# Attention scores of a metaformer block as fp32 products of 32 rows per head, four heads on four row strips of TensorE

## The diff under test

The selection table, its load, the low parts of keys and queries and the stacks are gone. The projection's weights are laid out with 32 columns per head (12 used), so that a projection of 128 output rows gives four heads at once, in their places; the window rows stand behind the 12 rows of each head. ScalarE copies the keys and one group's queries out of PSUM as fp32, VectorE the other group's. Scores are plain fp32 products of 32 rows, four heads on four row strips. Each head has a bank of its own (0 to 7) for both forms of the scores. The maxima run in four pairs one behind the other, minus the maximum is apart from scores_b, the exponentials of the last four heads are taken by chunk over two banks, and the scaling of xo is split between ScalarE and GpSimd.

```diff
-GROW = GHEADS * D
-LOW_ROW, WIN_ROW = 64, GROW
-COMPACT = LOW_ROW + GROW
-PARTS = 3
-MASK_ROW = PARTS * D
+HROW = P // GHEADS
+MASK_ROW = D
...
-        kq_part = sb("kq_part", [COMPACT, GROUPS, 2, TOK], F32R)
-        kq_st = sb("kq_st", [P, PAIRS, 2, TOK], F32R)
+        k_rows, q_rows = [sb(f"{n}_rows", [P, GROUPS, TOK]) for n in "kq"]
...
-        XT, POOLED, COARSE, VPROJ = (4, 5), 1, 6, 7
-        KQ, STACK = (2, 3), (4, 5, 2, 3)
-        SCORE_A, SCORE_B, PV = (0, 1, 4, 5, 2, 3, 2, 3), (0, 1, 4, 5, 0, 1, 2, 3), (7, 4)
+        XT, POOLED, COARSE, VPROJ = (0, 1), 2, 6, 7
+        KQ = (4, 5)
+        REP, PV, ZMAP = 0, (1, 2), 3
...
+            pool.wait_ge(xo_scaled, 1)
+            nc.gpsimd.tensor_tensor(xo_diag[:, :, :], xo_own[:, :, :], own_head.unsqueeze(2).to_broadcast([P, HEADS, D]),
+                                    ALU.mult).then_inc(xo_done, 1)
...
-            def rounded(g):
-                act.wait_ge(kq_psum, g + 1)
-                nc.scalar.activation(kq_part[:, g, :, :], bank(KQ[g])[0:COMPACT, :].rearrange("p (n k) -> p n k", n=2), ACT.Copy).then_inc(kq_hi, 1)
-
-            def stacked(t):
-                act.wait_ge(stack_psum, t + 1)
-                nc.scalar.activation(kq_st[:, t, :, :], bank(STACK[t]).rearrange("p (n k) -> p n k", n=2), ACT.Copy).then_inc(kq_ready, 1)
-
-            def exp_chunks(h, some):
+            def keys(g):
+                act.wait_ge(k_psum, g + 1)
+                nc.scalar.activation(k_rows[:, g, :], bank(KQ[g])[:, 0:TOK], ACT.Copy).then_inc(k_ready, 1)
+
+            def exps(h):
                 act.wait_ge(b_psum, h + 1)
-                scores = bank(SCORE_B[h]).rearrange("p (c q) -> p c q", c=CHUNKS)
-                nc.scalar.activation(probs[:, h, some, :], scores[:, some, :], ACT.Exp, scale=SCALE).then_inc(exp_done, 1)
-
-            def exps(h):
-                exp_chunks(h, slice(0, CHUNKS))
-
-            rounded(0)
-            rounded(1)
+                scores = bank(h).rearrange("p (c q) -> p c q", c=CHUNKS)
+                nc.scalar.activation(probs[:, h, :, :], scores, ACT.Exp, scale=SCALE).then_inc(exp_done, 1)
+
+            def exp_chunk(h, c):
+                act.wait_ge(b_psum, h + 2)
+                nc.scalar.activation(probs[:, h:h + 2, c, :], ps[:, h:h + 2, TOK * c:TOK * c + TOK], ACT.Exp, scale=SCALE).then_inc(exp_done, 1)
+
+            keys(0)
+            keys(1)
             act.wait_ge(top_neg_done, 1)
             nc.scalar.activation(ec[:, :], bank(COARSE)[:, SC_AT:SC_AT + NWIN], ACT.Exp, bias=top_neg[:, 0:1], scale=COARSE_SCALE,
                                  accum_out=ec_sum[:, 0:1]).then_inc(ec_done, 1)
-            stacked(0)
-            stacked(1)
-
-            stacked(2)
-            stacked(3)
+            act.wait_ge(q_psum, 2)
+            nc.scalar.activation(q_rows[:, 1, :], bank(KQ[1])[:, TOK:2 * TOK], ACT.Copy).then_inc(q_ready[1], 1)
+            act.wait_ge(ec_rec_done, 1)
+            act.wait_ge(xo_psum, 1)
+            nc.scalar.activation(xo_own[:, :, :].rearrange("p h d -> p (h d)"), bank(COARSE)[:, 0:C], ACT.Identity,
+                                 scale=ec_rec[:, 0:1]).then_inc(xo_scaled, 1)
             act.wait_ge(small_in, 16)
             nc.scalar.activation(pw_part[:, :], pw_sb, ACT.Copy, scale=1.0 / C, accum_out=pw_mid[:, C:C + 1]).then_inc(pw_mean_done, 1)
-            for h in range(HEADS - 2):
+            for h in range(GHEADS):
                 exps(h)
-
-            for c in range(CHUNKS):
-                exp_chunks(6, slice(c, c + 1))
-                exp_chunks(7, slice(c, c + 1))
+            for c in range(CHUNKS):
+                for h in range(GHEADS, HEADS, 2):
+                    exp_chunk(h, c)
...
-            def low_parts(g):
-                low = slice(LOW_ROW, COMPACT)
-                dve.wait_ge(kq_hi, g + 1)
-                nc.vector.tensor_tensor(kq_part[low, g, :, :], bank(KQ[g])[low, :].rearrange("p (n k) -> p n k", n=2),
-                                        kq_part[low, g, :, :].bitcast(F32), ALU.subtract).then_inc(kq_low, 1)
-
             nc.vector.tensor_scalar(top_neg[:, :], top[:, 0:1], -COARSE_SCALE, None, ALU.mult).then_inc(top_neg_done, 1)
-            low_parts(0)
-            low_parts(1)
+            dve.wait_ge(q_psum, 1)
+            nc.vector.tensor_copy(q_rows[:, 0, :], bank(KQ[0])[:, TOK:2 * TOK]).then_inc(q_ready[0], 1)
...
+            dve.wait_ge(ec_done, 1)
+            nc.vector.reciprocal(ec_rec[:, :], ec_sum[:, :]).then_inc(ec_rec_done, 1)
 
             def maxima(h, heads):
                 dve.wait_ge(a_psum, h + heads)
-                some = ps[:, SCORE_A[h]:SCORE_A[h] + heads, :].rearrange("p b (c k) -> p (b c) k", c=CHUNKS)
+                some = ps[:, h:h + heads, :].rearrange("p b (c k) -> p (b c) k", c=CHUNKS)
                 nc.vector.tensor_reduce(row_max[:, h:h + heads, :].rearrange("p h c -> p (h c)"), some, AX.X, ALU.max).then_inc(a_max, heads)
 
-            for t in range(PAIRS - 1):
+            for t in range(PAIRS):
                 maxima(2 * t, 2)
 
-            dve.wait_ge(ec_done, 1)
-            nc.vector.reciprocal(ec_rec[:, :], ec_sum[:, :]).then_inc(ec_rec_done, 1)
-            dve.wait_ge(ec_rec_done, 1)
-            dve.wait_ge(xo_psum, 1)
-            nc.vector.scalar_tensor_tensor(out=xo_diag[:, :, :], in0=bank(COARSE)[:, 0:C].rearrange("p (h d) -> p h d", h=HEADS),
-                                           scalar=ec_rec[:, 0:1], in1=own_head.unsqueeze(2).to_broadcast([P, HEADS, D]),
-                                           op0=ALU.mult, op1=ALU.mult).then_inc(xo_done, 1)
-            maxima(HEADS - 2, 2)
...
             def window_rows(g):
-                return nc.tensor.matmul(bank(KQ[g])[0:COMPACT, 0:TOK], win_rows, in_window, start=False, stop=True, skip_group_check=True)
+                nc.tensor.matmul(bank(KQ[g])[:, 0:TOK], win_rows, in_window, start=False, stop=True, skip_group_check=True).then_inc(k_psum, 1)
+
+            def masked(g):
+                pe.wait_ge(k_ready, g + 1)
+                nc.tensor.matmul(bank(KQ[g])[:, TOK:2 * TOK], mask[:, GHEADS * g:GHEADS * g + GHEADS, :].rearrange("p a m -> p (a m)"), in_window,
+                                 start=False, stop=True, skip_group_check=True).then_inc(q_psum, 1)
...
             def project(g, w, tok, first=False):
                 for i, n in enumerate((1, 0)):
-                    nc.tensor.matmul(bank(KQ[g])[0:COMPACT, TOK * i:TOK * i + TOK], w[:, n, g, 0:COMPACT], tok[:, :],
+                    nc.tensor.matmul(bank(KQ[g])[:, TOK * i:TOK * i + TOK], w[:, n, g, :], tok[:, :],
                                      start=(first and i == 0), stop=False, skip_group_check=True)
-
-            def stack(t):
-                g, i = t // 2, t % 2
-                pe.wait_ge(kq_low, GROUPS if STACK[t] in KQ else g + 1)
-                for n in range(2):
-                    ins = nc.tensor.matmul(bank(STACK[t])[:, TOK * n:TOK * n + TOK], chooser[:, 2 * i + n, :], kq_part[:, g, n, :],
-                                           start=(n == 0), stop=(n == 0), skip_group_check=True)
-                nc.tensor.matmul(bank(STACK[t])[:, TOK:2 * TOK], mask[:, 2 * t:2 * t + 2, :].rearrange("p a m -> p (a m)"), in_window,
-                                 start=False, stop=True, skip_group_check=True).then_inc(stack_psum, 1)
...
+            pe.wait_ge(mask_done, 1)
+            masked(0)
+            masked(1)
...
-            def head_rows(h):
-                return slice(HALF * (h % 2), HALF * (h % 2) + HALF), h // 2
-
-
-            def scores_a(t):
-                pe.wait_ge(kq_ready, t + 1)
+            def tile_rows(h):
+                return slice(HROW * (h % GHEADS), HROW * (h % GHEADS) + HROW)
+
+            def scores_a(g):
+                pe.wait_ge(q_ready[g], 1)
                 for c in range(CHUNKS):
-                    for h in (2 * t, 2 * t + 1):
-                        rows, _ = head_rows(h)
-                        ins = nc.tensor.matmul(bank(SCORE_A[h])[:, TOK * c:TOK * c + TOK], kq_st[rows, t, 1, P * c:P * c + P],
-                                               kq_st[rows, t, 0, :], start=True, stop=True)
+                    for h in range(GHEADS * g, GHEADS * g + GHEADS):
+                        ins = nc.tensor.matmul(bank(h)[:, TOK * c:TOK * c + TOK], q_rows[tile_rows(h), g, P * c:P * c + P],
+                                               k_rows[tile_rows(h), g, :], start=True, stop=True)
                         if c == CHUNKS - 1:
                             ins.then_inc(a_psum, 1)
 
-
-            def scores_b(t):
+            def minus_max(t):
+                pe.wait_ge(a_max, 2 * t + 2)
                 for h in (2 * t, 2 * t + 1):
-                    dst = bank(SCORE_B[h]).rearrange("p (c q) -> p c q", c=CHUNKS)
+                    dst = bank(h).rearrange("p (c q) -> p c q", c=CHUNKS)
                     for c in range(CHUNKS):
```

(117 more changed lines are left out.)

## The program it belongs to

```python
xc = mean of x over 4x4 windows                      # 16 windows per image
q, k, v = heads(xc @ qkv_w.T)                        # 8 heads of d = 12
attn = einsum('bhqd,bhkd->bhqk', q, k) * scale
_, indices = top_k(attn, 4)
xo = softmax(attn) @ v                               # coarse branch
Q, K, V = heads(x @ qkv_w.T)                         # 256 tokens per image
# each query window attends to the tokens of its 4 chosen windows, per head
a2 = softmax(einsum(Qw, K[indices]) * scale)
yo = a2 @ V[indices]
z = 0.5 * dwconv3x3(repeat(xo, 4, 4)) + 0.5 * yo
z = dwconv3x3(z) @ pw_w.T + pw_b
x = x + z                                            # x was normalised over C before
h = gelu(einsum(ln(x), w1[e]) + b1[e])               # 4 experts, 96 -> 384 -> 96, all computed
x = x + sum_e masked_softmax_top2(e) * (h @ w2[e] + b2[e])
```

## Where the time went without the edit

| | |
|---|---|
| time, median of 3 runs | 43.81 us (43.57 to 43.86) |
| time of the profiled execution | 43.63 us |
| its span, slowest core (all cores) | 41.8 us (41.1 to 41.8) |
| granted TensorE clock, mean of each core | 1.0 of full speed (core 0: 0.992) |
| TensorE matmul busy | 38.2 us (91%) |
| TensorE weight load busy | 28.6 us (68%) |
| VectorE busy | 26.3 us (63%) |
| ScalarE busy | 19.5 us (47%) |
| GpSimd busy | 17.8 us (43%) |
| chain that ended last | PE 85%, DVE 7%, issue 1% |

### One profiled run, no edit

How to read it: one execution, slowest core, us unless ns; L and a number is a source line. 1 busy time by engine, 2 the same in 40 slices (tenths; PEclk the granted TensorE clock), 3 DMA queues, 4 the chain that set the end, 5 groups by cost and what they waited for, 6 DMA issues and landing times.

```text
span 41.8 us, 842 instructions; the slowest of 8 cores (41.1 to 41.8 us)
## 1 busy us (share of the span) xinstructions
PE 38.2 (91%) x283; PEld 28.6 (68%) x284; DVE 26.3 (63%) x100; ACT 19.5 (47%) x49; POOL 17.8 (43%) x37
## 2 busy tenths in 40 slices
PE   2999999998999999999998999999999999999700
PEld 1332365995876777775444889844899999999600
DVE  1856767459939997950317389785630688997510
ACT  0085055368397239793730089205395435533000
POOL 4940949930000599999999300091039200000000
PEclk9999999999999999999999999999999999999999
DMA  0089589889993000000000000000000000000011
GB/s 0 2 200 61 171 207 207 133 308 261 241 364 132 0 0 16 0 0 0 0 0 0 8 0 0 0 0 0 0 16 0 0 0 0 0 0 0 0 49 45
DMA packets 1715, 2.53 MB, mean 61 GB/s; under 512 B 480, under 2 KB 1472, under 8 KB 1712
## 3 DMA queue, kind: packets, MB, share of 16 engines
q1 hardware_dynamic: 1520, 2.33, 21.2%
q10 hardware_dynamic: 192, 0.16, 3.9%
HBM read 2.39 MB, written 0.10 MB: 60 GB/s over the span
## 4 chain that ended last, share of the span: by engine, by line
PE 85%; DVE 7%; issue 1%
PE ps L629 18%; PE ps L850 12%; PE ps L718 6%; PE ps L807 6%; PE ps L733 5%; PE ps L838 5%; PE ps L724 4%; PE ps L708 4%; PE ps L841 3%; PE ps L839 3%; PE ps L667 3%; PE ps L660 3%; DVE kq_part L456 2%; PE ps L790 2%; PE ps L741 1%
## 5 line engine op out<-in xcount | busy, mean ns | idle before, releaser
L629 PE MATMUL ps<-const-bfloat16-1.0 128*128 128x512 bf16 x22 | 8.3, 515 | 0.8 <-PEq L965 0.8
L850 PE MATMUL ps<-w_sb,hid 128*128 128x96 f32 x48 | 6.6, 269 | 0.0
L394 ACT ACTIVATE hid<-ps 128x256 f32<-128x256 f32 x12 | 4.5, 384 | 3.7 <-PE ps L841 3.7
L850 PEld LDWEIGHTS ps<-w_sb,hid 128*128 128x128 f32 x48 | 6.1, 191 | 0.0
L629 PEld LDWEIGHTS ps<-const-bfloat16-1.0 128*128 128x128 bf16 x23 | 3.0, 132 | 3.9 <-issue 3.0
L347 ACT ACTIVATE probs<-ps 128x512 f32<-128x512 f32 (+1 forms) x10 | 4.5, 513 | 2.4 <-PE ps L724 2.4
L475 DVE TENSOR_REDUCE row_max<-ps 128x4 fp32r<-128x1024 f32 x4 | 4.7, 1220 | 0.8 <-PE ps L708 0.8
L838 PE MATMUL ps<-t_hi,w_hi 97*128 97x256 f32 x12 | 4.2, 352 | 0.0
L304 POOL TENSOR_TENSOR w_lo<-w_sb,w_hi 97x384 fp32r<-97x384 f32 x4 | 4.0, 1001 | 0.3
L839 PE MATMUL ps<-t_hi,w_lo 97*128 97x256 f32 x12 | 3.3, 280 | 0.0
L841 PE MATMUL ps<-t_lo,w_hi 97*128 97x256 f32 x12 | 3.2, 281 | 0.0
(11 more groups left out here) (155 smaller groups left out, 80.3 us busy)
## 6 DMA issues: line engine op xcount, KB each, us to landing
w_sb<-in_w SPq DMA_DIRECT2D x1, 672.0 KB, 6.8
w_sb<-in_w SPq DMA_DIRECT2D x1, 576.0 KB, 7.6
upc_sb<-in_upc SPq DMA_DIRECT2D x1, 248.0 KB, 6.1
b_sb<-in_b SPq DMA_DIRECT2D x1, 192.0 KB, 7.5
choose_b<-in_choose SPq DMA_DIRECT2D x1, 112.0 KB, 3.6
wts<-in_qkv ACTq DMA_DIRECT2D x1, 108.0 KB, 4.2
small_sb<-in_small SPq DMA_DIRECT2D x1, 103.7 KB, 3.6
out<-acc SPq DMA_DIRECT2D x2, 48.0 KB, 1.5
```

Source lines behind the costliest of these rows:

```text
L394: nc.scalar.activation(hid[:, n, :], bank(UP[n % len(UP)])[:, 0:TOK], ACT.Gelu).then_inc(hid_done, 1)
L629: nc.tensor.matmul(bank(k)[:, 0:blocks * P], ones(P), ones(blocks * P), start=True, stop=True)
L850: ins = nc.tensor.matmul(bank(Y[e][c])[:, C * c:C * c + C], hid[:, n, P * c:P * c + P], w2_sb[:, n, :], start=(j == 0 and (c == 0 or Y[e][ ...
```

## Timing with the edit

Change in run time: +2.6%.

The changed kernel takes 44.91 us (median, 44.88 to 44.95) against 43.84 us before (43.57 to 43.87): a ratio of 1.0258, 95% interval 1.0228 to 1.0289. It is slower by 1.07 us. The profiled execution took 44.91 us, with spans of 42.1 to 42.7 us on the eight cores (before 41.1 to 41.8) and a granted TensorE clock of 0.995 to 1.0.

What follows compares the result with a forecast made beforehand. TensorE was taken as the limit from 10.5 us to the weighing's end; 1.5 us saved in front went back to maxima, wider score groups and exponentials, netting +0.25 us. Predicted 44.0 us, range 43.2 to 45.0.

Steps and rivals of the forecast that it cites:

- the outcome called likeliest: Whole kernel: time the same as before, chance 0.40, against faster 0.25 and slower 0.35.
- The sum: Chain to the end of the weighing: 21.65 us against 21.39 before, put at +0.25 us.
- the saving in front: Ahead of the scores: low parts, tables and stacks leave the chain, 1.5 us saved, given back later.
- 4.3 against 3.2: Score products on TensorE: four groups of eight fp32 products at 1.08 us each, 4.3 us against 3.2 before.
- The overlap of four row strips: Score products on TensorE: four row strips overlap, so eight fp32 products take 0.85 + 0.23 = 1.08 us.
- The rival in which only two strips overlap: Score groups: 1.9 us each, three on the chain add 2.6, kernel 46.6 us; strongest way to slower (slower: 0.35).
- The wait for the first two maxima: Ahead of the first scores_b group: it waits for two maxima of 1.2 us, which run to 14.35 us.
- The exponentials at the end: Behind the last scores: four heads' exponentials, 2.19 us, stand ahead of the last quarter of the weighing, 0.5 us.
- the last scores came at 19.50 us, not at 18.95: End of the score stage on TensorE: last scores were put at 18.95 us, against 19.45 before.
- Minus the maximum, right behind that wait: On TensorE after the first two maxima, ahead of the first scores_b group: put at 0.5 us.
- The two products that replicate xo: On TensorE between two steps of minus the maximum, ahead of the last scores: put at 0.66 us.
- the last score group: Last term on TensorE before the final exponentials: eight fp32 products on four row strips, put at 1.08 us.

## Looking back

### Why the prediction held in most of its steps and was too low by 0.9 us

The prediction was 44.0 us with a range of 43.2 to 45.0; the kernel took 44.91 us against 43.84. The time lies inside the range, but only 0.09 us below its upper end, while the outcome called likeliest, no change, was wrong. The sum came out 0.25 us above the kernel before, and the loss was 1.07 us: that the range still held it is partly luck, since its upper end was not worked out from any step.

- **The main cause of the slowdown.** The change starts the scores 1.13 us earlier (10.80 us instead of 11.93), and the score stretch, from the first scores to the end of the last, gives all of it back: 8.70 us instead of 7.52, so that the last scores end at 19.50 us against 19.45. The net loss is made behind them. Four heads now end together, their four exponentials take 2.05 us on ScalarE, and the weighing of the values ends 2.73 us after the last scores instead of 1.94. With two of those four exponentials left out (the weighing reads the other heads' instead) the changed kernel took 43.77 us, no longer than the kernel before (43.78 us in the same series); left out of the kernel before, they changed nothing (43.82 us).
- **Why the saving in front did not last.** A plain fp32 product stands in the trace as two records of about 0.21 us, four passes in all, against one record of 0.107 us for a rounded (fp32r) product. The four groups of scores take 1.07 + 1.15 + 1.07 + 1.16 = 4.45 us, where the kernel before has 7 x 0.43 + 0.23 = 3.24. The prediction said 4.3 against 3.2, and this step held, but not all of it counts: the second group (1.15 us) runs beside the first two maxima on VectorE, which end at 14.37 us, and so it is the other three groups and these maxima that fill the stretch. With one pass for the second form of the scores (keys on the partitions) alone, the score stretch fell by 1.26 us and the kernel took 43.52 us, 1.39 less than the changed one.
- **The overlap of four row strips held.** A row strip is 32 or 64 of TensorE's 128 rows, with a product of its own. The prediction argued the overlap from two strips of 64 rows and from the weighing on four column strips in the kernel before. Sixteen records are 3.41 us of passes (16 x 0.213, an estimate from 0.107 us a pass), and they took 1.07 to 1.16 us: a factor of 2.9 to 3.2. The Trainium skill, "TensorE: Matmul & The Clock Gate", section "Measured speedup vs the span model", gives 3.07 for four row tiles at 512 columns; this trace, at 256 columns, agrees. The rival in which only two strips overlap (46.6 us) did not happen.
- **The wait for the first two maxima held.** The scores are made twice, first with the queries and then with the keys on the partitions; the maxima are taken from the first form. The prediction let the first group of the second form wait for two maxima that end at 14.35 us; they ended at 14.37. It had not counted the 0.68 us in which TensorE waits for ScalarE to scale xo, the output of the coarse branch. That this cost almost nothing is luck: with the second score group and the first four products of minus the maximum behind that wait, TensorE was ready for the next four just as the second maximum ended.
- **The exponentials at the end held.** They were put at 2.19 us with 0.5 us of weighing behind them, 2.69 together; measured were 2.05 + 0.04 + 0.64 = 2.73.
- **What failed: the last scores came at 19.50 us, not at 18.95.** The terms behind the second maximum were too small. Minus the maximum, right behind that wait, was put at 0.5 us; its four products began 0.05 us after the maximum's end and took 0.74 us (the second of them began 0.22 us after the first, where such products otherwise follow each other every 0.12 us), so that the first group of the second form began at 15.15 us instead of 14.85. This is 0.30 us, more than half of the miss. The two products that replicate xo took 0.10 + 0.43 + 0.27 = 0.80 us instead of 0.66, and the last score group 1.16 instead of 1.08. The prediction's own terms also add up to 18.99 and not to 18.95. These come to 0.30 + 0.14 + 0.08 + 0.04 = 0.56, the whole of the 0.55. The "1.5 us saved in front" was also too much: it was 1.13.
- **What the sum left out.** The chain up to the end of the weighing is longer by 0.84 us and the slowest span by 0.9, the measured time by 1.07. The rest lies outside the chain that was compared; no run tells where, and it stays open.
- **The order was free to be better.** With the two replication products moved behind the first half of the weighing, into the wait for the exponentials, the kernel took 43.91 us with nothing left out. With the last four heads made two at a time again it took 45.00 us: the weighing shrank by 0.87 us, and the last scores came 0.99 us later, since two heads on two strips took 1.06 us, as long as four on four. So the exponentials can be covered by other work on TensorE, and not by going back to pairs. The loss has no single cause: each of three steps (one pass for the second form, two exponentials fewer, the replication moved) takes off 1.00 to 1.39 us by itself, about the whole loss.

### What to carry to other kernels

Packing small fp32 products on four row strips bought a factor of about 3, but it also makes all strips' results ready at one moment: price the next engine's work on the last group (here four exponentials of 0.5 us each) as exposed, and look for independent products that can stand behind the last group instead of ahead of it. An engine that holds 85% of the chain can lose that place at the end of a stage only; compare the stretches start to last product and last product to end separately, since here the start of the scores, the score stretch and the tail behind it moved by -1.13, +1.18 and +0.79 us. Where two engines arrive at a wait almost together, the chain names one of them only: look when the result of the other came, as with the second maximum here, 0.05 us ahead of the products that need it.

### What the runs showed of the hardware

- With both forms of the scores in one pass, the granted clock fell on some cores: on the slowest one to 1.2 GHz, from before 12.9 until after 22 us. With four passes for the first form and one for the second, all cores kept 1.0 in all ten executions, so the passes of the first form make the difference. The idle time ahead of minus the maximum does not explain it by itself, since TensorE was busy for 1.00 of 1.70 us on that core and for 1.01 of 1.70 us in the changed kernel at the full clock; the reason stays open. At the low clock the eight products of minus the maximum took 2.00 us instead of 1.26, and the kernel 45.53 us, although a core at the full clock needed 1.89 us less than in the changed kernel from the first scores to the last.
- A change of tile shape cost 0.1 to 0.2 us. Four score products on two strips took 0.43 us after a change and 0.23 without one. Four products of minus the maximum took 0.66 us after a change, and eight in a row took 1.20 us with the replication moved away, so that the second four took 0.54. The Trainium skill, "TensorEngine Tiling (Array Packing)", section "Key Properties", says that a change of tiling mode drains the engine; both agree with it, with 0.20 and 0.12 us.
- Products right behind a wait cost more than in a row. In a row the products of minus the maximum follow each other every 0.12 us, and four added 0.54 us. The four that waited for the second maximum ended 0.79 us after it, without a change of tile shape: 0.05 us until the first began, 0.22 us from there to the second, and the rest at the usual pace.
